# Attention by pairs of heads: single projections with a swap by transfer, a new order of the pair, and denominators from four 32-column parts of the array

## The chip, the core and the metric

One core of one Trainium2 chip runs the whole kernel. The metric is the device time of one execution in microseconds; runs of the kernel before and of a changed kernel are compared on the same chip. TensorE (PE) multiplies, VectorE (DVE), ScalarE (ACT) and GpSimd (POOL) do elementwise work, and SyncE (SP) issues the transfers of this stage.

## The reference

For 16 sequences of 512 tokens with 256 features, `x = x + attention(xn) + ffn(xn)`, with `xn` the layer norm of `x`. The stage that the change touches is the attention:

```python
c_q = h @ w_down_q.T;  c_kv = h @ w_down_kv.T            # 128 wide
q = (c_q @ w_up_q.T)...; k = (c_kv @ w_up_k.T)...; v = (c_kv @ w_up_v.T)...   # 16 heads of 64
e, o = (xr[..., 0::2], xr[..., 1::2])                    # rotary embedding of q and k
rot = jnp.stack([e * cos - o * sin, e * sin + o * cos], axis=-1).reshape(xr.shape)
scores = jnp.einsum('bhqd,bhkd->bhqk', q, k) * scale
attn = jax.nn.softmax(scores, axis=-1)
out = jnp.einsum('bhqk,bhkd->bhqd', attn, v)
out = out @ w_out.T + residual
```

The ffn routes each token to one of 8 experts; the choice of the tokens (a search for a threshold by counting) is computed on VectorE in small steps inside the attention stage.

## The kernel before

Three stages run one after another: layer norm (to about 141 us), attention (to about 2915 us), and the ffn. The attention stage goes over 16 sequences (a loop over 7 twos, even and odd, and the last two written out). A sequence has 8 pairs of heads; `p` is the pair in the sequence and `g` the pair over all sequences. Each engine has its own program, the order of which is written out by hand; semaphores tie them. Everything is FP32 or FP32R; q and k are kept as a rounded part and a remainder, `qC`, `kA` (rounded, with the remainder of k in the other 64 partitions), `qD` (remainder of q and, below it, the negated row maxima), `kB` (rounded k and ones).

In the body of pair `p` TensorE does for pair `p` the scores (`scores`, L513 and L514, 16 matmuls into two ring slots), the product with V (`times_v`, L524) and the denominators (`denominators`, L534); for pair `p+1` the search for the row maxima (`maxima`, L496, four turns through the one tile `mb`, reduced by VectorE in `reduce`, L870, and transposed in `maxima_rows`, L501); and for pair `p+2` the projections (`project`, L436 to L438). Projections, denominators, the routing's totals (`total`, L544) and lists all pass through one PSUM bank, `xb`; `x_order` writes down their order, and each waits until the one before has been read.

The rotary embedding needs each value and its neighbour. Before, the weights exist twice, once with neighbouring columns swapped, so q and k are projected twice ("qA", "qB", "kA", "kB"); VectorE multiplies by cos or signed sin (`rotate`, L878), GpSimd adds (`sum_q`, `sum_k`, L998 and L1005), ScalarE rounds into both halves (`rounded`, `rounded_k`, L661 to L670), VectorE and GpSimd form the remainders (`k_rest` L861, `q_rest` L866 and L991). Row maxima are spread from 8 partitions over a diagonal by VectorE (`row_maxima`, L884). GpSimd adds the exponentials of two key tiles (`add_half`, L1012, into `halves`), ones times these give the denominators in 64 partitions of each head, VectorE transposes them (`den_rows`, L893), takes 16 reciprocals (L897), spreads them (L899) and normalises (`normalise`, L906).

After pair 7 follow the output projection (`out_pair`, L557), VectorE's sum with the residual (L954), and the next sequence's `values` into `V` (ScalarE copies, L688). SyncE loads and stores `zr` once a sequence.

VectorE's routing steps are `route_first` (at the body's start: candidates, L762, comparison L763, count L765) and `route_second` (at its end: L772 to L774, after `take_total`, L732). Routing fills pairs 0 to 13 of each 16.

## Time and profile before

| | |
|---|---|
| median of 3 runs | 3395.17 us (3388.63 to 3403.9) |
| the profiled execution, its own time | 3401.81 us |
| its span, first to last instruction | 3400.0 us |
| mean granted TensorE clock | 0.954 |
| busy: TensorE, its weight loads | 85%, 53% |
| busy: VectorE, ScalarE, GpSimd | 68%, 43%, 45% |
| GpSimd's sums of exponentials (L1012) | 256, 2.377 us each |
| transfers | 100.81 MB, 30 GB/s over the span |

Busy shares are means over the span. "Idle before" in a row is the engine's wait ahead of the instruction, with what released it in brackets. A matmul's row gives the time to its modelled end; the distance to the next start is shorter, as matmuls overlap.

### The profile page before, as it was taken

The numbers are of one execution on the slowest core, as the hardware profiler recorded it, in microseconds if no ns is written. First come the engines' busy times: TensorE is split into PE (matmuls) and PEld (weight loads), VectorE is DVE, ScalarE is ACT, GpSimd is POOL, SyncE is SP. The second block draws the span as 40 slices with busy tenths as digits, with TensorE's granted clock in tenths as the row PEclk, the third lists the DMA queues.
The fourth block names the chain that finished last, engine by engine and source line by source line (L and its number), as shares of the span: only waits on it lengthen the run. The fifth ranks groups of instructions, "written<-read, shape, count | busy, mean of one in ns | idle before, by whom it ended". The sixth has DMA issues, their size and how long they took to land. (4 is left out here: it accounts for less than half of the span.)

```text
span 3400.0 us, 40779 instructions
## 1 busy us (share of the span) xinstructions
PE 2886.4 (85%) x12466; PEld 1801.7 (53%) x12466; DVE 2308.9 (68%) x3526; ACT 1463.6 (43%) x1959; POOL 1518.0 (45%) x945
## 2 busy tenths in 40 slices
PE   4578888888888888888888888888888998598887
PEld 1244545454545454545454545454545454477777
DVE  4468686868686858685868586868686757265665
ACT  3445454535454545454535354545444544122322
POOL 2135353435353535343535343535343757444543
PEclk8789999999999999999999999999999999799999
DMA  6300000000000000000000000000000000323231
GB/s 229 136 1 7 13 7 14 7 13 7 14 7 13 7 14 7 13 7 14 7 13 7 14 7 13 7 14 7 13 7 13 7 13 1 96 83 108 82 109 38
DMA packets 77829, 100.81 MB, mean 30 GB/s; under 512 B 16689, under 2 KB 60593, under 8 KB 77361
## 3 DMA queue, kind: packets, MB, share of 16 engines
q1 hardware_dynamic: 67248, 72.97, 6.6%
q0 software_dynamic: 10368, 25.21, 2.3%
q8 instruction: 109, 1.79, 0.2%
q14 instruction: 104, 0.84, 0.1%
HBM read 64.57 MB, written 33.59 MB: 29 GB/s over the span
## 5 line engine op out<-in xcount | busy, mean ns | idle before, releaser
L1012 POOL TENSOR_TENSOR at_halves<-at_probs 128x1024 f32<-128x1024 f32 x256 | 608.4, 2377 | 546.6 <-ACT at_probs L678 393.6
L678 ACT ACTIVATE at_probs<-at_ring 128x1024 f32<-128x1024 f32 x512 | 511.8, 1023 | 645.1 <-PE at_ring L514 645.1
L870 DVE TENSOR_REDUCE at_mx<-at_maxima 128x2 f32<-128x1024 f32 x512 | 618.8, 1209 | 110.8 <-PE at_maxima L496 110.6
L524 PE MATMUL at_out<-at_probs,at_V 128*64 128x512 f32 x2048 | 507.3, 618 | 0.0
L496 PE MATMUL at_maxima<-at_kA,at_qC 128*128 128x512 f32 x1024 | 374.7, 448 | 155.8 <-DVE at_mx L870 127.8
L513 PE MATMUL at_ring<-at_qC,at_kA 128*128 128x512 f32 x1024 | 430.3, 420 | 0.8 <-ACT at_V L688 0.3
L514 PE MATMUL at_ring<-at_qD,at_kB 72*128 72x512 f32 x1024 | 414.1, 404 | 0.0
L991 POOL TENSOR_TENSOR at_qD<-at_qr,at_qC 64x512 fp32r<-64x512 f32 x128 | 184.6, 1442 | 461.6 <-ACT at_kA L665 461.4
L861 DVE TENSOR_TENSOR at_kA<-at_kr,at_kA 64x512 fp32r<-64x512 f32 x256 | 193.1, 754 | 245.4 <-ACT at_kA L665 227.2
L496 PEld LDWEIGHTS at_maxima<-at_kA,at_qC 128*128 128x128 f32 x1024 | 171.4, 198 | 294.4 <-DVE at_mx L870 165.3
L998 POOL TENSOR_TENSOR at_qr<-at_rot 128x512 f32<-128x512 f32 x128 | 164.2, 1283 | 285.7 <-DVE at_rot L878 285.7
L513 PEld LDWEIGHTS at_ring<-at_qC,at_kA 128*128 128x128 f32 x1024 | 201.0, 196 | 146.2 <-issue 96.8
L524 PEld LDWEIGHTS at_out<-at_probs,at_V 128*64 128x64 f32 x2048 | 139.8, 141 | 250.6 <-issue 233.5
L665 ACT CAST at_kA<-at_kr 64x512 fp32r<-64x512 f32 x256 | 157.9, 617 | 264.8 <-POOL at_kr L1005 262.8
L1253 PE MATMUL ff_ps_o<-ff_w,ff_hh 128*128 128x256 f32 x1536 | 210.3, 288 | 39.8 <-DVE ff_hh L1331 39.8
L534 PE MATMUL at_mixed<-at_halves,ones 128*64 128x512 f32 x1024 | 241.6, 592 | 0.0
L688 ACT COPY at_V<-at_ring 128x1024 f32<-128x1024 f32 x64 | 64.9, 1014 | 388.7 <-PE at_ring L438 388.7
L1253 PEld LDWEIGHTS ff_ps_o<-ff_w,ff_hh 128*128 128x128 f32 x1536 | 201.8, 192 | 55.8 <-DVE ff_hh L1331 48.0
L557 PE MATMUL at_maxima<-at_wo,at_oT 128*128 128x256 f32 x1024 | 225.3, 381 | 0.0
L514 PEld LDWEIGHTS at_ring<-at_qD,at_kB 72*128 72x128 f32 x1024 | 200.3, 196 | 41.1
L878 DVE TENSOR_TENSOR at_rot<-at_mixed,at_cos 128x512 f32<-128x512 f32 x256 | 177.0, 691 | 55.7 <-PE at_mixed L438 50.1
L557 PEld LDWEIGHTS at_maxima<-at_wo,at_oT 128*128 128x128 f32 x1024 | 193.2, 190 | 38.6 <-issue 13.0
(165 smaller groups left out, 4836.2 us busy)
## 6 DMA issues: line engine op xcount, KB each, us to landing
rows_scratch<-ln_zb SPq DMA_DIRECT2D x16, 1024.0 KB, 8.6
at_zr<-rows_scratch SPq DMA_DIRECT2D x32, 512.0 KB, 3.4
ff_raw<-in_w SPq DMA_DIRECT2D x16, 1024.0 KB, 8.2
ln_x<-in_x SPq DMA_DIRECT2D x16, 512.0 KB, 3.4
rows_scratch<-at_zr SPq DMA_DIRECT2D x16, 512.0 KB, 3.1
raw_wq<-in_wq SPq DMA_DIRECT2D x1, 1024.0 KB
raw_wk<-in_wk SPq DMA_DIRECT2D x1, 1024.0 KB
at_wo<-in_woT SPq DMA_DIRECT2D x1, 1024.0 KB
```

The source lines that it names most:

```text
L496: last = T.matmul(mb[:, i], qC[:, par, head, q * P:(q + 1) * P], kA[:, par, head], start=True, stop=True)
L513: T.matmul(slot[:, head], kA[:, par, head, keys], qC[:, par, head], start=True, stop=False)
L514: last = T.matmul(slot[:, head], kB[0:DH + MROWS, par, head, keys], qD[0:DH + MROWS, par, head], start=False, stop=True)
L524: last = T.matmul(po[head * DH:(head + 1) * DH], V[:, kt, h * DH:(h + 1) * DH], probs[:, p % 2, kt, head], start=(kt == 0), stop=(kt == TQ ...
L534: last = T.matmul(xb[head * DH:(head + 1) * DH], t["ones"][:, 0:DH], halves[:, half, head], start=(half == 0), stop=(half == 1))
L557: last = T.matmul(mb[:, q // 2, (q % 2) * D:(q % 2 + 1) * D], oT[:, p, q * P:(q + 1) * P], wo[:, p], start=(p == 0 and q % 2 == 0), stop=( ...
L678: A.activation(probs[:, p % 2, kt], ring[ring_local(b, "S", p, kt) % 2][:], ACT.Exp, scale=SCALE).then_inc(ring_read, 1)
L861: V_.tensor_tensor(kA[o, par, head], kr[s], kA[s, par, head].bitcast(F32), ALU.subtract).then_inc(alo_ready, 1)
L870: V_.tensor_reduce(mx[:, 2 * j:2 * j + 2], mb[:], AX.X, ALU.max, negate=True).then_inc(m_read, 1)
L991: G.tensor_tensor(qD[0:DH, p % 2, 0], qr[0:DH], qC[0:DH, p % 2, 0].bitcast(F32), ALU.subtract).then_inc(qlo_ready, 1)
L1012: G.tensor_tensor(halves[:, half], probs[:, p % 2, 2 * half], probs[:, p % 2, 2 * half + 1], ALU.add).then_inc(halves_added, 1)
L1253: last = T.matmul(acc(q), xx, ww, start=(f == 0 and m == 0 and q % 2 == 0), stop=(f == NF - 1 and m == 2), skip_group_check=True)
```

## The change

Single projections: `wq` and `wk` are kept once. One product of the projection with cos and with signed sin is formed in one VectorE instruction of 1024 elements (`turns`), and the sin half is crossed between neighbouring partitions by two transfers of 64 partitions (`cross`). ScalarE rounds each head once, and transfers stack the copies (`stack`). The row maxima are copied by ScalarE (`maxima_copied`), and one transfer puts them into one row of `qD` (`spread_maxima`), so `kB` and `qD` are used with 65 rows instead of 72. ScalarE rounds for pair `p+2` in pair `p`, and VectorE's first remainder is formed there too. Denominators: eight matmuls with 32 columns of ones, for two key tiles and two heads side by side in four parts of 32 partitions; after the transpose a small matmul with a 0/1 matrix (`merge`) adds the two parts of a head, and the reciprocals are read from PSUM.

```diff
+            def cross(n, what, g):
+                w, done, summed = (0, q_crossed, qr_ready) if what == "q" else (1, k_crossed, kr_ready)
+                sp.wait_ge(x_read, n + 1)
...
+                sp.dma_start(crossed[0::2, w], rot[1::2, w, 1]).then_inc(done, 16)
+                sp.dma_start(crossed[1::2, w], rot[0::2, w, 1]).then_inc(done, 16)
+            def stack(g, p, head):
...
+                sp.wait_ge(hi_ready, 2 * g + head + 1)
+                sp.dma_start(qC[o, par, head].bitcast(F32), qC[s, par, head].bitcast(F32)).then_inc(q_stacked[head], 16)
+                sp.dma_start(kB[0:DH, par, head].bitcast(F32), kA[s, par, head].bitcast(F32)).then_inc(k_stacked[head], 16)
+            def spread_maxima(g, p):
+                sp.wait_ge(m_copied, g + 1)
+                sp.dma_start(qD[DH:DH + 1, p % 2].rearrange("o h (t n) -> o (h t) n", t=TQ).bitcast(F32),
+                             mrows[:].bitcast(F32)).then_inc(m_rows, 16)
 # SyncE, body of a pair
+                    if not last or p + 1 < PAIRS:
+                        stack(g + 1, p + 1, 0)
+                    spread_maxima(g, p)
+                    if not last or p + 1 < PAIRS:
+                        stack(g + 1, p + 1, 1)
+                    if not last or p + 2 < PAIRS:
+                        for what in ("q", "k"):
+                            cross(x_at(xs, (what, p + 2)), what, g + 2)
 # x_order
-                order += [(w, p + 2) for w in ("qA", "qB", "kA")] if ahead else []
+                order += [("q", p + 2)] if ahead else []
+                order += [("sum", p - 1)] if p else []
+                order += [("k", p + 2)] if ahead else []
                 order += [("total", p)] if kind in TOTALS and TOTALS[kind] + p < SUMS else []
-                order += [("kB", p + 2)] if ahead else []
 # TensorE: denominators
-            def denominators(b, xs, g, p):
+            def denominators(b, xs, p):
                 pe.wait_ge(x_read, x_at(xs, ("den", p)))
-                for half in range(2):
-                    pe.wait_ge(halves_added, 2 * g + half + 1)
+                pe.wait_ge(ring_read, ring_at(b, "S", p, TQ - 1) + 1)
+                for half in range(TQ // 2):
                     for head in range(2):
-                        last = T.matmul(xb[head * DH:(head + 1) * DH], t["ones"][:, 0:DH], halves[:, half, head],
-                                        start=(half == 0), stop=(half == 1))
+                        for j in range(2):
+                            r = 32 * (2 * head + j)
+                            last = T.matmul(xb[r:r + 32], t["ones"][:, 0:32], probs[:, p % 2, 2 * half + j, head],
+                                            start=(half == 0), stop=(half == TQ // 2 - 1))
+            def den_merged(xs, p):
+                pe.wait_ge(x_read, x_at(xs, ("sum", p)))
+                T.matmul(xb[:, 0:S // 32], t["merge"][:], rec[:, ::32], start=True, stop=True).then_inc(x_full, 1)
 # TensorE, body of a pair
+                    mxs(0)
+                    proj("q")
                     scores(b, g, p, 0)
+                    mxs(1)
                     scores(b, g, p, 1)
-                    mxs(0)
-                    proj("qA")
-                    mxs(1)
+                    if p:
+                        den_merged(xs, p - 1)
+                    mxs(2)
                     scores(b, g, p, 2)
-                    proj("qB")
-                    mxs(2)
+                    proj("k")
                     scores(b, g, p, 3)
-                    proj("kA")
...
+                    mxs(3)
+                    for kt in range(TQ - 1):
+                        times_v(b, g, p, kt)
+                    if nxt:
+                        maxima_rows(g + 1)
+                    if ("total", p) in X[xs[1]]:
+                        total(xs, i, p)
...
-                    denominators(b, xs, g, p)
+                    denominators(b, xs, p)
                     times_v(b, g, p, TQ - 1)
 # ScalarE, body of a pair
-                    if nxt:
-                        rounded(g + 1, p + 1, 0, done)
-                        rounded(g + 1, p + 1, 1, None)
-                        rounded_k(p + 1)
                     exps(b, g, p, 0)
...
                     exps(b, g, p, 3)
+                    if after:
+                        rounded(g + 2, p + 2, 0, ring_at(b, "S", p, TQ - 1) + 1)
+                    if nxt:
+                        maxima_copied(g + 1)
+                    if after:
+                        rounded(g + 2, p + 2, 1, None)
 # VectorE, body of a pair
                     if nxt:
-                        k_rest(g + 1, p + 1, 0)
                         k_rest(g + 1, p + 1, 1)
                         q_rest(g + 1, p + 1)
                     if p:
                         den_rows(xs, g - 1, p - 1)
                     red(0)
-                    turn("qA")
+                    turn("q")
+                    red(1)
                     if p:
                         reciprocals(xs, g - 1, p - 1)
-                    red(1)
-                    if p:
                         normalise(b, last, g - 1, p - 1)
-                    turn("qB")
                     red(2)
-                    turn("kA")
+                    turn("k")
+                    red(3)
+                    if ahead:
+                        k_rest(g + 2, p + 2, 0)
                     if ("total", p) in X[xs[1]]:
                         take_total(xs, p)
-                    red(3)
-                    turn("kB")
-                    if nxt:
-                        row_maxima(g + 1, p + 1)
                     route_second(i, xs, last_two, PAIRS * odd + p)
 # GpSimd
-            def add_half(b, xs, g, p, half):
...
-                G.tensor_tensor(halves[:, half], probs[:, p % 2, 2 * half], probs[:, p % 2, 2 * half + 1],
-                                ALU.add).then_inc(halves_added, 1)
```

## Rows read from the trace of the kernel before

**Rows 1.** Timeline of VectorE: start us, us, instruction; the sum that ends a sequence.
```profile
1054.89 1.22 DVE L954 TENSOR_TENSOR at_zr<-at_zr,at_maxima 128x1024 f32<-128x1024 f32 x1 [12.39 <-PE at_maxima L557]
...
1399.70 1.22 DVE L954 TENSOR_TENSOR at_zr<-at_zr,at_maxima 128x1024 f32<-128x1024 f32 x1 [12.40 <-PE at_maxima L557]
```

**Rows 2.** Timeline of TensorE, one pair.
```profile
1440.36 0.27 PE L501 MATMUL at_maxima<-ident,at_mx 128*8 128x128 f32 x1 [0.62 <-DVE at_mx L870]
1440.56 2.79 PE L524 MATMUL at_out<-at_probs,at_V 128*64 128x512 f32 x12
1443.19 1.89 PE L534 MATMUL at_mixed<-at_halves,ones 128*64 128x512 f32 x8
...
1445.87 0.50 PE L513 MATMUL at_ring<-at_qC,at_kA 128*128 128x512 f32 x1
...
1447.85 0.40 PE L496 MATMUL at_maxima<-at_kA,at_qC 128*128 128x512 f32 x1
...
1455.84 0.38 PE L544 MATMUL at_mixed<-at_rt_cnt,ones 128*128 128x7 f32 x2 [0.86 <-DVE at_rot L878]
...
1458.11 0.27 PE L501 MATMUL at_maxima<-ident,at_mx 128*8 128x128 f32 x1 [0.62 <-DVE at_mx L870]
```

**Rows 3.** Timeline of VectorE, the same pair.
```profile
1440.93 1.22 DVE L884 TENSOR_TENSOR at_qD<-at_maxima,at_own 8x1024 fp32r<-8x1024 f32 x1
...
1443.02 1.70 DVE L763 TENSOR_TENSOR at_rt_ge<-at_rt_v,at_rt_cand 128x448 f32<-128x448 f32 x1
...
1445.62 1.40 DVE L861 TENSOR_TENSOR at_kA<-at_kr,at_kA 64x512 fp32r<-64x512 f32 x2 [0.24 <-DVE at_rt_cnt L765]
...
1447.55 0.71 DVE L893 STREAM_TRANSPOSE at_rec<-at_mixed 128x512 f32<-128x512 f32 x1
...
1450.39 0.24 DVE L897 RECIPROCAL at_rec_col<-at_rec 128x16 f32<-128x16 f32 x1
...
1451.31 1.19 DVE L870 TENSOR_REDUCE at_mx<-at_maxima 128x2 f32<-128x1024 f32 x1
1452.41 0.67 DVE L906 TENSOR_TENSOR at_oT<-at_out,at_rec 128x512 f32<-128x512 f32 x1
```

**Rows 4.** Timelines of GpSimd and ScalarE, the next pair: sum of k, its cast.
```profile
1458.73 1.27 POOL L1005 TENSOR_TENSOR at_kr<-at_rot 128x512 f32<-128x512 f32 x1 [0.94 <-DVE at_rot L878]
...
1460.03 0.62 ACT L665 CAST at_kA<-at_kr 64x512 fp32r<-64x512 f32 x1 [3.42 <-POOL at_kr L1005]
```

**Rows 5.** Timeline of TensorE: the maxima's transposes around a pair without routing.
```profile
1534.06 0.27 PE L501 MATMUL at_maxima<-ident,at_mx 128*8 128x128 f32 x1 [0.20 <-DVE at_mx L870]
...
1550.60 0.27 PE L501 MATMUL at_maxima<-ident,at_mx 128*8 128x128 f32 x1 [0.19 <-DVE at_mx L870]
```

**Rows 6.** Timeline of TensorE at the seam between two sequences.
```profile
1385.48 14.08 PE L557 MATMUL at_maxima<-at_wo,at_oT 128*128 128x256 f32 x64
...
1408.89 0.74 PE L496 MATMUL at_maxima<-at_kA,at_qC 128*128 128x512 f32 x2 [1.40 <-DVE at_kA L861]
...
1412.53 1.22 PE L496 MATMUL at_maxima<-at_kA,at_qC 128*128 128x512 f32 x2 [2.21 <-DVE at_mx L870]
```

**Rows 7.** Timelines of VectorE and GpSimd at the same seam.
```profile
1401.03 0.63 DVE L763 TENSOR_TENSOR at_rt_ge<-at_rt_v,at_rt_cand 128x448 f32<-128x448 f32 x1
...
1408.15 0.69 DVE L861 TENSOR_TENSOR at_kA<-at_kr,at_kA 64x512 fp32r<-64x512 f32 x1 [5.84 <-ACT at_kA L665]
...
1408.19 1.79 POOL L991 TENSOR_TENSOR at_qD<-at_qr,at_qC 64x512 fp32r<-64x512 f32 x1 [26.32 <-ACT at_kA L665]
```

**Rows 8.** Windows: us, busy by engine, then PEclk, DMA share, GB/s.
```profile
1411.20:1418.00 6.80, 5.47 (x13) 4.32 (x14) 4.25 (x6) 2.93 (x4) 2.68 (x2) 0.50 0.00 0
```

**Rows 9.** DMA issues (KB each, median us to landing) and SyncE's timeline.
```profile
at_zr<-rows_scratch SPq DMA_DIRECT2D x32, 512.0 KB, 3.4
...
ones<-in_ones SPq DMA_DIRECT2D x1, 64.0 KB, 1.9
...
1400.95 0.40 SPq L422 DMA_DIRECT2D rows_scratch<-at_zr  x1
```

More of the change, by code:

```diff
@@ L426, in _ @@
             sp.sem_inc(res_stored, STORED0)
+            for p in range(2):
+                for j, what in enumerate(("q", "k")):
+                    cross(2 * p + j, what, p)
+                if p == 0:
+                    for head in range(2):
+                        stack(0, 0, head)
             each_pair(sp, body)
@@ L665, in rounded @@
                 A.copy(kA[s, par, head], kr[s]).then_inc(hi_ready, 1)
-            def rounded_k(p):
-                par = p % 2
-                for head in range(2):
-                    last = A.copy(kB[0:DH, par, head], kr[head * DH:(head + 1) * DH])
-                last.then_inc(kb_ready, 1)
             def exps(b, g, p, kt):
@@ L691, in body @@
                     nxt = not last or p + 1 < PAIRS
-                    done = ring_at(b, "V") if p == 0 else ring_at(b, "S", p - 1, TQ - 1) + 1
-                    if nxt:
-                        rounded(g + 1, p + 1, 0, done)
-                        rounded(g + 1, p + 1, 1, None)
-                        rounded_k(p + 1)
+                    after = not last or p + 2 < PAIRS
                     exps(b, g, p, 0)
```

182 lines of the change are left out of this document (94 added, 88 removed).

## The prediction

> **What bounds the kernel now.** I read the page first: TensorE is busy 85% and VectorE 68% of the span, and the forty slices are alike from 200 to 2915 us. That is the attention stage; the chain that ended last lies in the stage after it, which the change leaves alone. Two sequences take 344.8 us there [rows 1]. Next the timeline of one pair, engine by engine. A pair recurs every 17.75 us [rows 2]. TensorE is not its limit: it stands 0.86 us for the rotation, 0.62 us for a reduction [rows 2], and about 1 us more at two other reductions. VectorE has under 2 us of waits in the pair. So the two run in lockstep, through one maxima tile and one shared PSUM bank, with VectorE the fuller. Last I read the seam between sequences [rows 6, 7]. The output projection takes 14.1 us; then ScalarE, free only after its V copies, rounds q and k of the next pair, VectorE stands 5.84 us for it, TensorE 1.40 and 2.21 us within 5 us, and its granted clock is 0.50 for the next 6.8 us [rows 8], half speed, which takes 3.4 us of work away. Each of the 16 seams shows that dip.
>
> **The change, part by part.** Times below count from the end of the denominators' transpose (L893).
>
> *VectorE up to the rotation of k.* Four rotations of 512 columns (each like L906: 0.67 us, the next instruction 0.60 us later) become two of 1024, like the reduction (1.19 us long, 1.10 apart) [rows 3]: nothing gained. The spread of row maxima (L884, 1.22 us) leaves VectorE [rows 3]. Order: reduction 0, rotation of q from 1.15 (TensorE's q projection starts as the transpose frees the bank); reduction 1 at 2.5, since its maxima now come after q's projection and scores 0 (seven matmuls at 0.247 us, eight of them filling 1445.87 to 1447.85 [rows 2]); reciprocal, transpose, normalise end at 5.2 (0.92 us from reciprocal to the end of the transpose, then 0.60 [rows 3]); reduction 2 to 6.4; rotation of k to 7.6.
>
> *The leg that is new.* The swapped projection is replaced by two transfers between neighbouring partitions, and VectorE's remainder of k for pair p+2 now stands in pair p, ahead of taking the total. So VectorE waits there for: SyncE's wait and two issues (0.15 + 0.40), the second transfer's landing, GpSimd's sum (1.27), ScalarE's cast (0.62) [rows 4, 9], three hops (0.15). A transfer of 128 KB has no such row; below it stands 64 KB with 1.9 us, above it 512 KB with 3.4 [rows 9]. I take 2.1, near the small one; issue to landing of both is then 2.65 and the leg 4.7 us. VectorE resumes at 12.3; only reduction 3 (to 8.8) hides in it, 3.5 us are a wait.
>
> *After it:* remainder 0.75, total 0.2, route step 0.84 (end of L884 to L763), comparison 0.66 instead of 1.74, as it no longer runs beside GpSimd's remainder (0.63 alone, 1.70 beside it [rows 3, 7]; GpSimd starts its own with VectorE's and is done 1.8 us later [rows 7], before the comparison), count 0.86, two remainders 1.29, transpose 0.7 [rows 3]: 5.3. Period 7.6 + 4.7 + 5.3 = 17.6 us against 17.75. The removed work is spent on the wait.
>
> *TensorE* loses six projection matmuls (1.5 us) and gains a small one (0.4, like L544 [rows 2]). In order it is past the total at 10.3 (three of four products with V take 2.6 [rows 2]), then the denominators wait for the bank until VectorE has taken the total at 13.25: a stand of 2.95 us in one piece. Denominators and the last product took 2.68 us (1443.19 to 1445.87 [rows 2]), the next maxima 0.75, so these are ready at 16.55; VectorE comes at 17.55. TensorE has 1.0 us to spare.
>
> *Denominators.* Four matmuls in two parts of 64 columns took 1.72 us; now eight in four parts of 32. If four run side by side: 1.72. If two at a time: 3.4. If one at a time: 6.9. I take 1.72, as the row shows two parts side by side. The Trainium skill (TensorE: Matmul & The Clock Gate, "Measured speedup vs the span model") gives three column parts 2.38 times, not three; an estimate by that is some 2.2 us, inside the spare 1.0 us, so it would alter nothing.
>
> *GpSimd* loses both sums, *ScalarE* four of eight casts and gains a small copy: neither sets the end. *SyncE* gets nine transfers a pair, in order. The stack of pair p+2 is released at 12.3 and lands at 14.5, the maxima row near 15; their readers come at 15.8 and 18.3. After a seam these queue behind the 512 KB store (3.4 us [rows 9]) and are wanted 6 us after the output projection: hidden, by under 1 us. Without that cover each us costs one per sequence, 16 in all.
>
> *Where the pair is not the regular one.* Latents of the next sequence (12 matmuls, 3 us) now fall into TensorE's stand and cost 0.8 (their GpSimd remainder), where they lengthened a pair by about 3. Pair 14 of 16, with no routing, has 16.54 now [rows 5] and gets 15.95 (the second remainder waits for ScalarE's next two casts). At the seam the rounding is done a pair earlier, so VectorE's wait of 5.84 and both TensorE waits go: from one origin to the next 15.8 + 14.1 + 0.4 + values 5.9 + 0.4 = 36.6 with routing, 33.3 without.
>
> *Sum.* Two sequences: 12 x 17.6 + 17.3 + 15.95 + 0.8 + 36.6 + 33.3 = 315.2, against 344.8: 29.6 less, 207 for seven such twos. The last two sequences, nearly without routing, keep the seams' and latents' gain, about 10 each: 20. Four projections fewer at the stage's start: 8. Together 235.
>
> *TensorE's clock.* A stand of 1.40 and 2.21 us around 1.3 us of work was followed by 6.8 us at 0.50 [rows 6, 8]. The new stand of 2.95 us in every routed pair should bring such a fall each time. Half of 3.4 to 6.8 us is 1.7 to 3.4 us of work delayed, less 1.0 to spare: 0.7 to 2.4. I take 1.0, as part of each fall lies in the stand itself. 13 routed pairs in each of seven twos: 91 us, and 0.5 in 35 others: 17. Net 235 - 108 = 127 us less. The profiled execution took 3401.8 us (span 3400.0), 6.6 above the median of 3395.2: 3275 against its own time, 3268 against the median; I say 3265.
>
> A rule of the Trainium skill speaks against the change here (TensorE: Matmul & The Clock Gate, "HAM oscillation — how this bites in real kernels"): a loop in which the array waits in every round goes cold in every round and pays the warm-up each time. By it the fall comes in all 91 pairs; it is the second rival below, and the seams' rows agree with it.
>
> **The rivals.**
> - *The clock costs nothing.* Then 235 less: 3160. For it: the stand is 2.95 us where the seam had 3.6 in 5 us. Against: shorter dips also occur in regular pairs, whose longest single wait is 0.86 us. 0.17.
> - *The clock costs its full price,* 2.4 a routed pair: 91 x 1.4 = 127 more, 3390, no change. 0.12.
> - *The transfers land late.* With the 512 KB row's 3.4 the leg grows by 1.3 us, paid in about 120 pairs: 156 more, 3420. Against: a quarter of the bytes, and nothing else on the queue. 0.08. The Trainium skill (DMA: Bandwidth & Descriptors, "Anatomy of one DMA — SWDGE (gpsimd) path") has about 2 us fixed plus bytes over 436 GB/s, an estimate of 2.3 us; by that, 0.2 a pair, 25 us more.
> - *Slower: the four parts do not run side by side.* The place is the denominators, on the path once they take over 2.7 us (1.72 + 1.0 spare). One at a time they add 4.2 us to some 110 pairs: 3730. From 3.9 us on it decides. 0.06. Two at a time add 0.7: 3345, 0.10.
> - *The removed work frees nothing at the seam* (the store's queue holds the stack back by over 4 us): 3330, within the forecast's own cases.
>
> **How the numbers follow.** A measurement of this kernel tells 0.5%, 17 us. Forecast (3180 to 3340) 0.47, clock free 0.17, two parts 0.10: faster. Full clock price 0.12: 0.10 within 0.5%, 0.01 to each side. Late transfers 0.08 and serial parts 0.06: slower. Faster 0.75, same 0.10, slower 0.15. The range runs from below the free clock (a transfer at 1.9 us takes another 25) to between full clock price and late transfers: 3125 to 3415, leaving out the serial parts and half of the late transfers.
>
> **What would show it.** VectorE's first remainder (L861's successor) waits 3.5 us for ScalarE's cast in each pair; the transfers land 2.1 us after issue; denominators are preceded by a 3 us stand of TensorE and take 1.7; the granted clock falls to 0.50 once a pair; the comparison takes 0.63 us; at the seam VectorE no longer waits for a cast; a regular pair takes 18.6 us, two sequences 329. The prediction is wrong if the leg is off by over 0.7 us, if the total is taken late for another reason, or if a fall of the clock delays more than the spare time bears.

## The result, and where the time went

The kernel with the change takes 3428.6 us (median of 4 runs, 3420.8 to 3430.8) against 3393.3 us (4 runs, 3388.6 to 3403.9) for the kernel before on the same chip: ratio 1.0095, 95% interval 1.0068 to 1.0122. It is slower by about 1%, where 3265 us was forecast. The profiled executions: span 3400.0 before, 3429.0 after.

The first reading is by stretches. Each sequence ends with VectorE's sum into `zr`; the ends give a stretch of 13 sequences, one of the last two sequences, and the rest (ffn). Windows of the kernel before, then of the kernel after; the columns are us, busy by engine, PEclk, DMA share, GB/s.

```profile
367.37:2601.18 2233.81, 1958.52 (x7972) 1149.55 (x7971) 1625.10 (x2518) 1035.12 (x1365) 970.56 (x546) 0.97 0.03 10
2601.18:2913.57 312.39, 284.62 (x1143) 163.64 (x1141) 195.29 (x252) 150.10 (x197) 202.82 (x141) 0.97 0.05 9
2913.57:3400.00 486.43, 397.69 (x2432) 353.43 (x2432) 278.11 (x305) 130.36 (x179) 227.08 (x164) 0.93 0.29 90
```

```profile
358.43:2566.79 2208.36, 1847.00 (x8388) 1080.70 (x8387) 1447.58 (x2205) 799.11 (x1053) 509.87 (x338) 0.94 0.21 60
2566.79:2945.66 378.87, 295.32 (x1219) 176.07 (x1217) 175.44 (x208) 113.81 (x148) 125.03 (x108) 0.83 0.20 48
2945.66:3429.00 483.34, 399.73 (x2432) 355.31 (x2432) 283.31 (x305) 130.29 (x179) 227.19 (x164) 0.93 0.29 91
```

The start and the first sequence give 8.9 us, 13 sequences give 25.5, the ffn 3.1; the last two sequences take 66.5 more. The sum is the 29.0 us between the spans. Three profiles of changed kernels whose loops are the same code had 2208, 2217 and 2195 us for the 13 sequences, and two of the kernel before 2234 and 2217; so a difference under some 20 us there, the 25.5 included, is hardly clear by one profile each. In the last two sequences all engines but TensorE have less work than before, and TensorE's busy time is 11 us longer at a lower clock (PEclk 0.83 against 0.97), so what is added there is waiting.

**A regular pair is nearly as forecast.** Timeline of VectorE after, one pair (it answers to [rows 3]; L949 is the denominators' transpose, L941 the rotation, L925 the remainder of k, L827 the comparison):

```profile
1078.79 0.71 DVE L949 STREAM_TRANSPOSE at_rec<-at_mixed 128x512 f32<-128x512 f32 x1
...
1085.86 1.22 DVE L941 TENSOR_TENSOR at_rot<-at_mixed,at_turns 128x1024 f32<-128x1024 f32 x1
...
1091.80 0.69 DVE L925 TENSOR_TENSOR at_kA<-at_kr,at_kA 64x512 fp32r<-64x512 f32 x1 [3.35 <-ACT at_kA L731]
...
1093.87 0.62 DVE L827 TENSOR_TENSOR at_rt_ge<-at_rt_v,at_rt_cand 128x448 f32<-128x448 f32 x1
...
1096.59 0.70 DVE L949 STREAM_TRANSPOSE at_rec<-at_mixed 128x512 f32<-128x512 f32 x1
```

From the end of one transpose (1079.50) to the end of the rotation of k is 7.6 us, from there to the remainder 4.7, from there to the end of the next transpose 5.5: 17.8. SyncE's queue and GpSimd in the leg: the second transfer is issued at 1087.77 and GpSimd's sum begins 2.08 us later.

```profile
1087.77 0.59 SPq L419 DMA_DIRECT2D at_crossed<-at_rot  x1
```

```profile
1089.85 1.26 POOL L1056 TENSOR_TENSOR at_kr<-at_rot,at_crossed 128x512 f32<-128x512 f32 x1 [3.71 <-DMA at_crossed<-at_rot]
```

Timeline of TensorE in the same and the next pair (it answers to [rows 2]; L552 transposes the maxima, L588 is the denominators):

```profile
1072.00 0.27 PE L552 MATMUL at_maxima<-ident,at_mx 128*8 128x128 f32 x1
...
1075.01 1.92 PE L588 MATMUL at_mixed<-at_probs,ones 128*32 128x512 f32 x16 [2.61 <-DVE at_rt_tot L796]
...
1089.84 0.27 PE L552 MATMUL at_maxima<-ident,at_mx 128*8 128x128 f32 x1
...
1092.81 2.77 PE L588 MATMUL at_mixed<-at_probs,ones 128*32 128x512 f32 x16 [2.57 <-DVE at_rt_tot L796]
...
1108.33 0.27 PE L552 MATMUL at_maxima<-ident,at_mx 128*8 128x128 f32 x1
```

The stand of 2.6 us is there in each regular pair. The 16 records of the denominators took 1.92 us at full clock (two parts: 1.89 for 8 records [rows 2]), so the four parts do run side by side. With a fall of the clock behind the stand they took 2.77, and the pair 18.49 us instead of 17.84. The fall does not come each time. Windows of these two pairs (the third number from the right is PEclk):

```profile
1071.90:1089.80 17.90, 13.87 (x69) 7.52 (x67) 13.64 (x21) 6.62 (x9) 4.32 (x3) 1.00 0.21 59
1089.80:1108.30 18.50, 15.21 (x69) 7.70 (x67) 13.65 (x21) 6.63 (x9) 4.33 (x3) 0.91 0.21 58
```

In the loop 64 stands ahead of the denominators are longer than 2.4 us; behind 29 of them the denominators took 1.92 us, behind the other 35 from 2.37 to 3.64.

**The last two sequences are not.** There GpSimd also issues 64 indirect writes of the token order, four or five behind each pair (`scatter_order`, L1063). DMA issues of the kernel after in 400 to 2350 us, then in 2640 to 2672 us (KB each, median us to landing):

```profile
at_qC<-at_qC SPq DMA_DIRECT2D x184, 128.0 KB, 2.2
at_kB<-at_kA SPq DMA_DIRECT2D x184, 128.0 KB, 2.4
```

```profile
at_qC<-at_qC SPq DMA_DIRECT2D x2, 128.0 KB, 6.4
at_kB<-at_kA SPq DMA_DIRECT2D x2, 128.0 KB, 8.8
```

GpSimd, SyncE's queue and TensorE in that stretch:

```profile
2652.98 0.96 POOL L1063 DMA_INDIRECT order_scratch<-token_ids,at_rt_ge  x1 [0.30 <-issue]
2670.22 1.27 POOL L1050 TENSOR_TENSOR at_qr<-at_rot,at_crossed 128x512 f32<-128x512 f32 x1 [14.98 <-DMA at_crossed<-at_rot]
```

```profile
2659.39 0.59 SPq L419 DMA_DIRECT2D at_crossed<-at_rot  x1
```

```profile
2654.96 1.19 PE L547 MATMUL at_maxima<-at_kA,at_qC 128*128 128x512 f32 x2 [5.02 <-DMA at_qC<-at_qC]
```

A transfer issued 5.5 us after the last of four scattered writes still took 10.8 us to be used, where 2.1 is usual. The DMA engines were not busy meanwhile. Their packets in 2658.8 to 2662 us, then in 2662 to 2666:

```profile
DMA packets 160, 0.26 MB, mean 82 GB/s; under 512 B 32, under 2 KB 32, under 8 KB 160
DMA packets 0, 0.00 MB, mean 0 GB/s; under 512 B 0, under 2 KB 0, under 8 KB 0
```

The 256 KB of the two transfers had been moved by 2662, 2.6 us after the second issue. In the next 4 us no packet moved at all, and GpSimd waited for the completion until 2670.22. Four scattered writes had been issued ahead of them, from 2648.71 on. Pairs beside scattered writes take 18.8 to 28.0 us, where the kernel before has 16.5 to 19.4 there, and 16.55 in most.

**The irregular pairs of the loop** also missed. In odd sequences the interval up to the fifth pair's transpose of the maxima is 19.7 us and the next 22.5, in even ones 19.3 and 19.5 (17.8 is regular). The kernel before has such pairs too. This transpose of its maxima stands 20.70 us ahead of the first of [rows 5]:

```profile
1513.36 0.27 PE L501 MATMUL at_maxima<-ident,at_mx 128*8 128x128 f32 x1 [0.20 <-DVE at_mx L870]
```

Of the 14 intervals within the two sequences of [rows 1], six are 17.75 us, one is 16.5, and seven are 18.1 to 20.9; they hold the next sequence's transposes and latents and the routing's list steps. The seams are 36.7 us behind an even sequence and 38.0 behind an odd one. VectorE and GpSimd in a pair of 22.5 us:

```profile
1133.99 2.85 DVE L930 TENSOR_TENSOR at_qD<-at_qr,at_qC 64x512 fp32r<-64x512 f32 x1
...
1147.95 1.23 DVE L934 TENSOR_REDUCE at_mx<-at_maxima 128x2 f32<-128x1024 f32 x1 [2.91 <-PE at_maxima L547]
```

```profile
1133.55 2.74 POOL L1038 TENSOR_TENSOR at_hs<-at_h,at_hs 128x1024 fp32r<-128x1024 f32 x1 [4.67 <-ACT at_hs L703]
```

VectorE's remainder of q (0.68 us elsewhere) takes 2.85 beside GpSimd's remainder of the next sequence, and the last reduction waits 2.91 for maxima that TensorE computes only after the 12 latent matmuls. SyncE's queue and TensorE at the seam behind an odd sequence (L466 is the store, L432 a stack of `qC`):

```profile
1204.85 0.41 SPq L466 DMA_DIRECT2D rows_scratch<-at_zr  x1
1209.51 0.51 SPq L432 DMA_DIRECT2D at_qC<-at_qC  x1
```

```profile
1211.76 0.73 PE L547 MATMUL at_maxima<-at_kA,at_qC 128*128 128x512 f32 x2 [2.46 <-DMA at_qC<-at_qC]
```

Behind an odd sequence the loop goes into its next turn. There the stack is issued 4.7 us after the store, and TensorE waits for it, 2.4 to 2.7 us in six seams of six. Behind an even sequence it is issued 1.2 us after the store, and TensorE does not wait.

### The profile page after: what moved, and what is told of

The parts are those of the page before. It is cut to its first block and busy times, and to the rows that moved or that the text cites. A ratio compares the mean times of both kernels' runs of the same rounds, so it can differ in the third digit from the quotient of the medians.

```text
span 3429.0 us, 43542 instructions
## 1 busy us (share of the span) xinstructions
PE 2771.7 (81%) x12978; PEld 1739.9 (51%) x12978; DVE 2097.5 (61%) x3142; ACT 1173.1 (34%) x1575; POOL 944.9 (28%) x689
## 5 line engine op out<-in xcount | busy, mean ns | idle before, releaser
L1050 POOL TENSOR_TENSOR at_qr<-at_rot,at_crossed 128x512 f32<-128x512 f32 x128 | 164.8, 1287 | 1346.9 <-DMA at_crossed<-at_rot 1346.9
L588 PE MATMUL at_mixed<-at_probs,ones 128*32 128x512 f32 x2048 | 303.0, 718 | 208.1 <-DVE at_rt_tot L796 199.2
L925 DVE TENSOR_TENSOR at_kA<-at_kr,at_kA 64x512 fp32r<-64x512 f32 x256 | 178.6, 698 | 440.8 <-ACT at_kA L731 416.0
L566 PE MATMUL at_ring<-at_qD,at_kB 65*128 65x512 f32 x1024 | 432.8, 423 | 0.0
L941 DVE TENSOR_TENSOR at_rot<-at_mixed,at_turns 128x1024 f32<-128x1024 f32 x256 | 312.5, 1221 | 60.9 <-PE at_mixed L488 56.5
L547 PEld LDWEIGHTS at_maxima<-at_kA,at_qC 128*128 128x128 f32 x1024 | 186.3, 205 | 295.4 <-issue 221.2
L1056 POOL TENSOR_TENSOR at_kr<-at_rot,at_crossed 128x512 f32<-128x512 f32 x128 | 161.9, 1265 | 482.8 <-DMA at_crossed<-at_rot 482.8
L566 PEld LDWEIGHTS at_ring<-at_qD,at_kB 65*128 65x128 f32 x1024 | 212.0, 207 | 50.4
L1043 POOL TENSOR_TENSOR at_qD<-at_qr,at_qC 64x512 fp32r<-64x512 f32 x128 | 211.9, 1656 | 63.6 <-ACT at_kA L731 63.3
L588 PEld LDWEIGHTS at_mixed<-at_probs,ones 128*32 128x32 f32 x2048 | 60.7, 120 | 317.2 <-issue 311.3
```

What stands on the lines that cost most here:

```text
L547: last = T.matmul(mb[:, i], qC[:, par, head, q * P:(q + 1) * P], kA[:, par, head], start=True, stop=True)
L566: last = T.matmul(slot[:, head], kB[0:DH + 1, par, head, keys], qD[0:DH + 1, par, head], start=False, stop=True)
L588: last = T.matmul(xb[r:r + 32], t["ones"][:, 0:32], probs[:, p % 2, 2 * half + j, head], start=(half == 0), stop=(half == TQ // 2 - 1))
L925: V_.tensor_tensor(kA[o, par, head], kr[s], kA[s, par, head].bitcast(F32), ALU.subtract).then_inc(alo_ready, 1)
L941: V_.tensor_tensor(rot[:, 0 if what == "q" else 1], xb[:].unsqueeze(1).broadcast_to([P, 2, S]), turns[:], ALU.mult).then_inc(x_read, 1)
L1043: G.tensor_tensor(qD[0:DH, p % 2, 0], qr[0:DH], qC[0:DH, p % 2, 0].bitcast(F32), ALU.subtract).then_inc(qlo_ready, 1)
```

## The experiments

Times are medians; ratios are to the kernel before, timed in the same rounds, with 95% intervals. "The loop" is the stretch of 13 sequences above (before 2233.8 us, after 2208.4).

### Scattered writes taken away from the transfers

```diff
-  scatter_order(range(NT * (k - 1) // (2 * PAIRS - 1), NT * k // (2 * PAIRS - 1)) if k else ())
+  if k == PAIRS - 1:
+      scatter_order(range(0, 14))
+  if k >= 2 * PAIRS - 2:
+      scatter_order(range(14 + 10 * (k - 2 * PAIRS + 2), 24 + 10 * (k - 2 * PAIRS + 2)))
   ...
   each_pair(pool, body)
+  scatter_order(range(34, NT))
```

So 14 are issued behind the last pair of the fifteenth sequence, ten behind each of the last two pairs (where no transfer of q or k is due any more), 30 after the last pair. The same edit was made to the kernel before as a control, and a third kernel has it with four memsets on GpSimd in the old place in 13 pairs. Four memsets take 3.98 us, four scattered writes with their gaps 5.2.

> The changed kernel with the 64 scattered writes of the token order moved: none between the transfers of q and k in the last two sequences, 14 at the seam between them, 10 each in the last two pairs, 30 after them. Theory: the last two sequences lost 66 us (312 to 379) because transfers issued beside or behind the scattered writes land late. Then the last two sequences fall from 379 to about 290 and some 20 us of scattering stand open after them: about 3360. Rival: the loss there is the clock and the new order of the pair; then the last two stay near 370 and the time rises by the open scattering to about 3445.

> Control: the kernel before with the same move of the scattered writes. Theory: nothing waits for transfers there, so the last two sequences keep their 312 us and only the open scattering is added, about 20 us: 3415. Rival: the scattered writes cost the kernel before as well (GpSimd's issues delay its sums); then it gains and stays at or below 3395.

> The kernel of the moved scattered writes, with four memsets of 1024 columns a pair on GpSimd in their old place (13 pairs), so that GpSimd is occupied about as long and no transfer is. Theory of the late transfers: within 10 us of the kernel without the memsets, some 3365. Rival, GpSimd's own time is what held the chain: most of the 66 us come back, 3420 or more.

Measured: the changed kernel with the move 3395.5 us, ratio 0.9979 (0.9961 to 0.9998); the kernel before with it 3445.2, ratio 1.0139 (1.0101 to 1.0178); with GpSimd kept busy 3395.5, ratio 0.9992 (0.9974 to 1.0009). The window of the last two sequences in the first of them:

```profile
2574.51:2904.08 329.57, 275.18 (x1219) 162.07 (x1217) 179.12 (x207) 113.63 (x148) 119.89 (x102) 0.91 0.23 55
```

378.9 us became 329.6, and the rest of the kernel took 25 us more for the open writes. The expected 290 and 3360 were not reached, and the trace shows one reason. The moved writes still meet two transfers that are waited for: the stack of `qC` at the seam, and the 4 KB row of maxima in the last pair. TensorE at the seam, then SyncE's queue and TensorE in the last pair:

```profile
2748.55 1.19 PE L547 MATMUL at_maxima<-at_kA,at_qC 128*128 128x512 f32 x2 [10.55 <-DMA at_qC<-at_qC]
```

```profile
2861.23 0.69 SPq L439 DMA_DIRECT2D at_qD<-at_mrows  x1
```

```profile
2876.25 0.77 PE L565 MATMUL at_ring<-at_qC,at_kA 128*128 128x512 f32 x1 [12.53 <-issue]
```

The seam takes 45.4 us where it took 33.6, and the last pair's scores start 15.0 us after the row was issued (5.5 in the regular pair above), behind a stand of 12.5. Adding 11.8 and up to 12.5 to the 49.3 gained puts the cost of the scattered writes beside the transfers at up to some 73 us, an estimate. It does not come from GpSimd's time, as the memsets brought no loss clear of the noise. The net gain of the move alone, 0.0116 of the time or 39 us with an uncertainty of some 11, is already about what the change lost, 0.0095 or 32 us.

In the kernel before, which awaits no transfer there, the move only costs: 43 to 48 us, where 20 were expected. Its last writes end 33 us behind the attention stage, those of the changed kernel 7 us behind it; so the control's loss is not what the open writes cost in the changed kernel.

### The stand filled with work

```diff
   total(xs, i, p)
+  for _ in range(10):
+      T.matmul(mb[:, 1], wv[:, 0, 0:P], wv[:, 0, 0:S], start=True, stop=True)
```

> The changed kernel with ten matmuls (512 columns, results unused) behind each total, in TensorE's stand before the denominators, so that TensorE stands 0.2 us instead of 2.6. Theory: falls of the granted clock follow the stand and cost 0.7 to 1.8 us a routed pair, so the share of half speed in the loop drops by more than half and the time by 40 to 80 us: 3370. Rival: the falls cost nothing, because TensorE has time to spare: within 10 us of 3429, or slower as the filling runs over.

Measured 3422.3 us, ratio 1.0058 (1.0036 to 1.008). Its loop (the same columns as above):

```profile
356.06:2558.19 2202.13, 1997.68 (x9218) 1222.08 (x9217) 1451.47 (x2206) 799.88 (x1053) 511.19 (x338) 0.97 0.21 60
```

The added products are read by nobody. The granted clock is back at 0.97 in the loop and the regular pairs are flat (17.81, 17.81, 17.86 us, where the changed kernel has 17.72, 17.88, 18.46), yet the loop is only 6 us shorter, within what equal loops differ by. The ratio is 0.0037 lower, 13 us, and as uncertain as that by the two intervals. The filling itself costs something in pairs that have no stand of that length (23.0 to 25.4 us instead of 22.5, seven times, about 13 us). Together that puts the clock's cost in this kernel at some 30 us at most, an estimate, and not at 108. The result lies nearer to the rival than to the 40 to 80 us of the theory.

### The leg taken off the path, and lengthened

In the first kernel VectorE's remainder of k moves to the next body:

```diff
   route_first(i, xs, last_two, PAIRS * odd + p)
   if nxt:
+      k_rest(g + 1, p + 1, 0)
       k_rest(g + 1, p + 1, 1)
   ...
   red(3)
-  if ahead:
-      k_rest(g + 2, p + 2, 0)
   ...
```

The one ahead of the first pair goes with it. In the second each transfer carries both halves of the rotation, of which one is read:

```diff
-  sp.dma_start(crossed[0::2, w], rot[1::2, w, 1]).then_inc(done, 16)
+  sp.dma_start(crossed[0::2, w], rot[1::2, w]).then_inc(done, 16)
   ...
```

> The changed kernel with VectorE's remainder of k for pair p+2 moved from the end of pair p (ahead of taking the total) to the start of pair p+1, behind the first routing step; nothing else differs. Theory (the leg of transfer, GpSimd's sum and cast is a wait on the path of each pair): the wait of 3.4 us ahead of that remainder goes, VectorE's total and routing steps run in the leg, TensorE's stand of 2.6 us ahead of the denominators goes too, and a pair takes some 16 us instead of 17.8: 100 pairs by 1.5 us, 150 us less, 3250 to 3320. Rival (TensorE's own order is the limit and VectorE's wait lies beside it): the wait only turns up at another line of VectorE, the pair stays at 17.5 or more, and the time at 3400 to 3440.

> The changed kernel with each transfer between neighbouring partitions doubled to 256 KB (both halves of the rotation are sent, one is read). Theory (the leg is on the path of each routed pair): if the landing takes X us longer, each of some 120 pairs takes X longer and VectorE's wait ahead of the remainder of k grows by X; at X = 0.5 to 1.3 us that is 60 to 150 us more, 3490 to 3580. Rival (the leg is covered): the same X in the landings and under 20 us in the time.

Measured: 3332.4 us, ratio 0.9799 (0.976 to 0.9838), and 3479.2 us, ratio 1.0241 (1.0199 to 1.0283). The waits of VectorE in 400 to 2480 us (us in total, times, longest) of the changed kernel, the later remainder, and the longer leg:

```profile
DVE at_kA L925 <- ACT at_kA L731: 299.2, 104, 3.9
```

```profile
DVE at_rt_tot L796 <- PE at_mixed L603: 146.9, 81, 1.8
...
DVE at_kA L925 <- ACT at_kA L731: 32.3, 20, 3.6
```

```profile
DVE at_kA L925 <- ACT at_kA L731: 325.2, 102, 4.4
```

And those of TensorE ahead of the denominators, in the same order:

```profile
PE at_mixed L588 <- DVE at_rt_tot L796: 175.7, 74, 3.0
```

```profile
PE at_mixed L588 <- DVE at_rt_tot L796: 24.6, 74, 0.3
```

```profile
PE at_mixed L588 <- DVE at_rt_tot L796: 194.6, 72, 3.6
```

Twice the bytes made the leg 0.32 us longer (median from the second issue to GpSimd's sum, 2.43 us against 2.11 for k), VectorE's mean wait rose from 2.88 to 3.19 us and the stand by the same. The time rose by 1.46% of 3400, 50 us, with an uncertainty of some 17 by the two intervals; 0.32 us in 120 pairs is 38 us. So the cause was smaller than guessed, and its effect is what the theory says within that uncertainty. Taking the leg off the path removed nine tenths of that wait and most of the stand, and 85 us of the loop (2208 to 2123); a regular pair fell from 17.8 to 16.1 us. A new wait of 1.83 us (146.9 in all) took half the place of the old one: for the total, which TensorE sends after its products with V. The kernel is 2% faster than before, though a little above the time expected.

### The two moves together

> The kernel above with the scattered writes of GpSimd also moved: 14 at the seam between the fifteenth and sixteenth sequence, 10 at each of the last two seams, 30 after the last pair. If the two causes are separate, the gains add: the move alone gave 33 us, so this lands 33 us below the kernel above, 3220 to 3285. Rival (with the leg off the path the late transfers cost nothing any more): the move costs its 43 us in the open and gains nothing, and this is slower than the kernel above.

Measured 3311.5 us, ratio 0.9737 (0.9698 to 0.9775), above the range expected. The moved writes gain 21 us here; whether that is less than the 39 before is not clear, as both differences have intervals of 10 to 20 us. The rival, no gain at all, is wrong.

### Each half of the change on the other order

The first kernel is the kernel before with only the new denominators, and with the reciprocals behind reduction 1, as they now wait for the merging matmul; in the second the changed kernel gets the old ones back, with GpSimd's sums ahead of its sums of q and k:

```diff
-  T.matmul(xb[head * DH:(head + 1) * DH], t["ones"][:, 0:DH], halves[:, half, head], ...)
+  T.matmul(xb[r:r + 32], t["ones"][:, 0:32], probs[:, p % 2, 2 * half + j, head], ...)
```

```diff
+  add_half(b, xs, g, p, 0)
   sum_q(g + 2)
+  add_half(b, xs, g, p, 1)
   sum_k(g + 2)
```

> The kernel before with only the second half of the change: denominators as eight matmuls in four parts of 32 columns, a small merging matmul, no sums on GpSimd. Theory (the denominators were never on the path, and four parts cost what two did): within 15 us of the kernel before. Rival (GpSimd's sums slowed VectorE by sharing its port): VectorE's copies and comparison get shorter and this is 30 to 100 us faster. Other rival (the merging matmul and the later reciprocal lengthen the path): 30 us or more slower.

> The changed kernel with the second half of the change undone: GpSimd adds the exponentials in two sums as in the kernel before, the denominators are four matmuls in two parts of 64 columns, and no merging matmul follows. The new order of a pair stays. Theory (in the new order TensorE waits for VectorE ahead of the denominators anyway, so the 0.4 us that the four parts cost in the kernel before are covered): within 20 us of the changed kernel's. Rival (the four parts cost what they cost in the kernel before, 48 us): 3370 to 3390. Other rival (GpSimd's sums hold back its sum of k, which is in the leg): 30 us or more slower.

Measured: 3445.7 us, ratio 1.0142 (1.0102 to 1.0182), and 3457.2 us, ratio 1.0152 (1.0132 to 1.0172). TensorE's timeline in the first (L500 the maxima's transpose, L542 the merging matmul; it answers to [rows 2]):

```profile
1454.26 0.40 PE L542 MATMUL at_mixed<-at_rec,merge 128*128 128x16 f32 x2
1454.50 0.48 PE L512 MATMUL at_ring<-at_qC,at_kA 128*128 128x512 f32 x1
...
1461.94 0.27 PE L500 MATMUL at_maxima<-ident,at_mx 128*8 128x128 f32 x1 [0.62 <-DVE at_mx L880]
...
1467.73 0.50 PE L512 MATMUL at_ring<-at_qC,at_kA 128*128 128x512 f32 x1
```

From the transpose to the next scores it is 5.79 us, where it was 5.51 [rows 2], and the merging matmul takes 0.24 more: 0.52 us more for TensorE. The pair went from 17.74 to 18.11 us; 128 times 0.37 is 47 us, the 48 measured. VectorE's comparison is as long as before (mean 1.33 us in both), so the removal of GpSimd's sums gave VectorE nothing. That in the old order TensorE is on the path fits these numbers.

In the new order, taking this half back costs 19 us by the ratios (the difference is 0.0057, with an uncertainty of some 0.0034). So the half of the change that cost 48 us in the old order gains in the new one. The stand covers TensorE's part, and GpSimd's sum of k begins 2.38 us after the second issue with the sums of exponentials and 2.11 without them (medians). How much each of the two does is not separated.

### TensorE's latents and GpSimd's remainder moved

```diff
-  if p == 4 and not last: transpose_z(...)
-  if p == 5 and not last: latents(...)
   mxs(3)
   ...
+  if p == 4 and not last: transpose_z(...)
+  if p == 5 and not last: latents(...)
   denominators(b, xs, p)
```

For GpSimd, in the other kernel:

```diff
   q_rest(g + 1, p + 1)
+  if p == 5 and not last: rest(hs[:, 1], h32[:], hs[:, 0], ...)
   ...
-  if p == 4 and not last: rest(hs[:, 1], h32[:], hs[:, 0], ...)
```

> The changed kernel with one thing moved: GpSimd's remainder of the next sequence's LayerNorm output (2.74 us) starts behind its remainder of q in the sixth pair of a sequence, not at the end of the fifth, where it runs beside VectorE's remainder of q and holds it for 2.85 us instead of 0.68. Theory (the two engines slow each other): the interval from the fifth to the sixth pair falls from 22.5 to some 20.3 us, 15 times: 30 us less, 3390 to 3410. Rival (latents of the sixth pair come out late then and hold the third reduction): the interval stays, the time within 10 us of the changed kernel's.

> The changed kernel with TensorE's transposes of the next sequence's rows (fifth pair) and its latents (sixth pair) moved from ahead of the last maxima to the stand in front of the denominators. Theory (where they stand they lengthen the path, and in the stand they are covered): the fifth pair is 0.8 us shorter and the sixth some 2, 15 times: 40 us less, 3375 to 3400. Rival (the stand is no longer there in these pairs, so they only change place): within 10 us of the changed kernel's.

> All moves together: VectorE's remainder of k later, the scattered writes at seams and the end, GpSimd's remainder and TensorE's latents moved. If the gains add, some 30 us from the remainder and up to 30 from the latents come on top of the 3311 us of the first two moves: 3240 to 3290. Rival (in that kernel no stand is left ahead of the denominators, so the latents gain nothing there): 3280 to 3300.

Measured: GpSimd's remainder alone 3444.1 us, ratio 1.0117 (1.0097 to 1.0138); the latents alone 3424.1, ratio 1.0049 (1.0029 to 1.0068); everything 3235.5, ratio 0.95 (0.9477 to 0.9524). Both single moves missed what was expected. The first says nothing on the collision, as that stayed: GpSimd's instruction still waited for ScalarE and began at 1142.30, and VectorE's remainder of q, begun at 1142.74, took 2.85 us again.

The second gained about 16 us of 40 by the ratios: in odd sequences the pair with the latents fell from 22.5 to 20.4 us, the next rose from 19.5 to 21.1, where the leg took over. With the leg off the path the two moves gained 76 us together, 3311 to 3235, a little more than expected.

### What did it in the last step, and scattered writes placed in a gap

The first kernel is the last one with GpSimd's remainder back in its place; the second moreover issues two scattered writes behind each `sum_q` of the last two sequences, and 34 at the end:

```diff
   sum_q(g + 2)
+  if k: scatter_order(range(2 * (k - 1), 2 * k))
   sum_k(g + 2)
```

> The fastest kernel so far (VectorE's remainder later, scattered writes at seams and the end, TensorE's latents and GpSimd's remainder moved; 3235 us) with GpSimd's remainder of the LayerNorm output put back to the end of the fifth pair. Theory (the latents alone brought the last step from 3311 to 3235 us, because there the stand of TensorE is gone and 3 us of work ahead of the last maxima lie on the path): within 15 us of 3235. Rival (GpSimd's remainder colliding with VectorE's is worth 2 us in 14 sequences): 3255 to 3270.

> The kernel above with the scattered writes placed otherwise: two in each of fifteen pairs, right behind GpSimd's sum of q, when the transfers of q have landed, and 34 behind the last pair; none at the middle seam. Theory (a scattered write costs only where a transfer is awaited beside it): the last two sequences take some 315 us instead of 328, and the end 4 us more: 5 to 15 us less than the kernel above. Rival (each scattered write reaches into the transfers of k that follow 2 us later): the pairs there go to 19 to 22 us as in the changed kernel, and the time is 20 us or more above the kernel above.

Measured: 3229.6 us, ratio 0.9499 (0.9463 to 0.9535), and 3267.5 us, ratio 0.9619 (0.9581 to 0.9658). So the move of the latents did it without GpSimd's, and the first is the fastest kernel here, 5% faster than before. Its loop and last two sequences:

```profile
347.90:2389.61 2041.71, 1803.40 (x8388) 1076.01 (x8387) 1430.42 (x2206) 798.40 (x1053) 463.40 (x338) 0.97 0.23 65
2389.61:2716.94 327.33, 273.06 (x1219) 159.95 (x1217) 179.59 (x208) 113.62 (x148) 121.56 (x104) 0.92 0.24 55
```

In it no remainder of q on VectorE collides any more (mean 0.683 us over 100, against 0.965 over 92 in the changed kernel): the collision is gone in this kernel though GpSimd's remainder stands in its old place, so the 76 us hold the latents and the collision together. In the gap, two writes instead of four or five cost as much as before, as the rival said; the last two sequences took 388.8 us. GpSimd and SyncE's queue there:

```profile
2455.07 0.96 POOL L1061 DMA_INDIRECT order_scratch<-token_ids,at_rt_ge  x1 [0.30 <-issue]
2464.64 1.26 POOL L1054 TENSOR_TENSOR at_kr<-at_rot,at_crossed 128x512 f32<-128x512 f32 x1 [8.61 <-DMA at_crossed<-at_rot]
```

```profile
2456.70 0.60 SPq L419 DMA_DIRECT2D at_crossed<-at_rot  x1
```

The transfer of k, issued 0.7 us behind the second write, was used after 7.9 us instead of 2.1. In the 13 pairs that have both, it was 3.9 to 9.7 us, median 7.4. So two scattered writes ahead of a transfer are enough to make it late; one alone was not tried.

### GpSimd's sums in the fast kernel

The edit of `add_half` above, made to the fastest kernel.

> The same kernel as the first of this group, but with GpSimd's two sums and the two-part denominators in place of the four parts and the merging matmul. Theory (now that TensorE has no stand of its own, its 0.5 us less of work counts, but the sums stand ahead of GpSimd's sum of k, which is in the leg): within 20 us either way. Rival (the sums delay the sum of k by 0.5 us or more a pair): 50 us or more slower. Other rival (TensorE's work decides): 30 to 50 us faster.

Measured 3281.2 us, ratio 0.9648 (0.9614 to 0.9682), 52 us slower than its partner. TensorE's waits in 400 to 2350 us, first the partner's, then its own:

```profile
PE at_maxima L547 <- DMA at_qC<-at_qC: 56.7, 60, 2.8
```

```profile
PE at_maxima L548 <- DMA at_qC<-at_qC: 110.1, 62, 3.2
```

The two profiles are 54 us apart. Of these the loop holds 34 (2075.6 us against 2041.7), about 0.3 us a pair; a regular pair went from 16.1 to 16.4. GpSimd begins its sum of k 2.38 us after the second issue instead of 2.11, because its sum of exponentials (2.35 us) is in the way, and the stack behind it is issued that much later. TensorE's mean wait for the stack rose by 0.83 us, from 0.95 to 1.78; the rest of this rise fits its own lessened work, 0.52 us a pair in the kernel before (above). The start holds 6 us more and the last two sequences 9 less. The remaining 23 us lie behind the attention stage: GpSimd's last scattered writes end 34 us behind it, where they ended 5 us behind it, and the ffn's gathers follow them. So with the order mended the second half of the change is worth some 30 us in the attention stage, and the rest depends on where the writes are put.

## Why the prediction was wrong

The mechanism of the regular pair was right and was read from the rows: 7.6, 4.7 and 5.3 us were forecast, 7.6, 4.7 and 5.5 measured; VectorE's wait 3.5 and 3.35; TensorE's stand 2.95 and 2.6; transfers 2.1 us to landing and 2.1 to use; the comparison 0.63 and 0.62 us; the denominators as fast in four parts as in two. The forecast was 127 us less than the profile of before, and the profile of after shows 29 more: they are 156 us apart. The last two sequences hold 86 of these, the fourteen ahead of them with the start 73, and the ffn gave back 3. The sum over the kernel failed in these steps:

- **"The last two sequences ... keep the seams' and latents' gain, about 10 each: 20."** They lost 66.5 us. The step took the pair without routing and left out the 64 scattered writes that GpSimd issues only there. In the kernel before nothing waits for a transfer in a pair, and after it eight transfers of 128 KB a pair are waited for. The writes account for up to some 73 of the 86 us, by the experiment that moved them; the rest is open.
- **"12 x 17.6".** The sum takes twelve of the fourteen pair intervals of two sequences as regular. In the kernel before only six are, and those with list steps, transposes and latents keep their extra after the change. The forecast thereby took 14.1 us off the pair intervals of two sequences (259.4 to 245.3 without the clock), though a regular pair was to gain only 0.15. They took 266.6.
- **"Latents ... now fall into TensorE's stand and cost 0.8."** They stand ahead of the last maxima in TensorE's order, some 3 us in front of the total, so they could not. The interval has 22.5 us in odd sequences and 19.5 in even ones, where a regular pair and 0.8 were forecast. With the latents really in the place assumed and the leg off the path, 76 us came back.
- **"The clock ... 91 us, and 17."** The falls came, with a loop at 0.94 instead of 0.97, but filling the stand won back 6 to 13 us, and the whole cost is some 30 at most, by estimate. A fall was priced at 1.0 us in each of 91 pairs and 0.5 in 35; in the pair shown it cost 0.65, and it came behind 35 of 64 stands. The Trainium skill (TensorE: Matmul & The Clock Gate, "HAM oscillation — how this bites in real kernels") has a loop whose array waits in every round cold in every round. By that rule the fall would come in all routed pairs, and the 29 stands with denominators at full clock behind them do not agree with it.
- **"33.3 without"** for a seam. In the last two sequences the seams are 33.6 us, and behind even sequences, with routing, 36.7 where 36.6 was forecast. But behind an odd sequence the loop goes into its next turn; SyncE issues the stack 3.4 us later there, TensorE waits 2.4 to 2.7 us for it, and the seam takes 38.0. "Hidden, by under 1 us" thus held for the queue behind the store, and failed where the loop turns, which the prediction did not look at. The seams of two sequences took 74.7 us where 69.9 were forecast.

For the fourteen sequences this adds up: seven times 21.3 us too little in the pair intervals is 149 us, of which 108 had been put down to the clock, and seven times 4.8 in the seams is 34; 75 in all, against the 73. So a term priced too high hid most of one that was left out. How much of the 21 us is the clock, the list steps, or the collision is not settled one by one; that moving the leg and the latents brings two sequences to 314 us (2 x 2041.7 / 13) is.

None of the rivals named the cause. "The transfers land late" came nearest in its number, 3420, but by luck: it meant 1.3 us in every pair, and what happened was 4 to 9 us in the last two sequences only.

The order of the pair was the gain left lying: the change removed some 180 us of VectorE's work in the loop (1625 to 1448) and put a wait of 300 us in its place.

## What to carry to other kernels

When a change puts transfers on the path, list every other DMA in every stretch of the kernel, the rare ones too, and price the stretch where they meet by itself. When a new dependency of 5 us enters a loop, place its consumer a stage later before judging the change: the same change was 1% slower with the remainder at the end of the pair and 5% faster with it, the latents and the scattered writes elsewhere. Count the kinds of pair in the trace before multiplying the regular one. Read the place of every moved block in each engine's order from the code; a block that "falls into a stand" must stand behind the signal that the others wait for.

## What the runs showed of the hardware

A transfer of 128 KB within SBUF took 2.2 to 2.4 us to land, and 6.4 to 8.8 beside four indirect writes of 128 single values each; one issued 5.5 us behind the last of these was used after 10.8 us, one issued 0.7 us behind two of them after 7.9. In the first of these two cases the bytes had been moved 2.6 us after the issue, and the DMA engines then moved no packet for 4 us. In the second they had been moved 1.9 us after it, and no packet moved in the 6.0 us until the use. So the completion was late and not the data, and the profile shows no writes that kept the engines busy meanwhile. The Trainium skill (DMA: Bandwidth & Descriptors, "Queues, rings and completion order") states that the increment of a semaphore lands only after every earlier write of the same DMA engine, across its queues. The late completions agree with that; which write each of them waited for, no run here shows.

Doubling a transfer from 128 to 256 KB added 0.32 us until it was used. Eight matmuls in four parts of 32 columns took 1.92 us where four in two parts of 64 took 1.89. A remainder of 64 x 512 on VectorE took 0.68 us alone and 2.85 beside GpSimd's of 128 x 1024 (2.74 us). Stands of 2.4 to 3 us on TensorE were followed by a fall of the granted clock in 35 cases of 64. A granted clock of 0.94 instead of 0.97 over 2200 us cost the kernel some 30 us at most, by estimate.
